# A mixture-of-experts layer in one program on eight cores: the router's gates computed for sixteen tiles at once, after the tile loop, instead of tile by tile inside it

### Which function is being tuned?

```python
h = _layernorm(x, axis=-1) * (1 + cb) + sb
# _L0_ffn_ref(h, ...):
x_norm = x / jnp.maximum(jnp.linalg.norm(x, axis=-1, keepdims=True), eps)
c_norm = centroids / jnp.maximum(jnp.linalg.norm(centroids, axis=-1, keepdims=True), eps)
cos_scores = jnp.einsum('bsd,ed->bse', x_norm, c_norm)
route_scores = jnp.einsum('bsd,ed->bse', x, w_route)
logits = cos_scores + route_scores
gates = _top_k_softmax(logits, TOP_K)        # softmax over the two largest of 8
h = jax.nn.gelu(jnp.einsum('bsd,edh->bseh', x, w1) + b1, approximate=False)
expert_out = jnp.einsum('bseh,ehd->bsed', h, w2) + b2
out = jnp.einsum('bse,bsed->bsd', gates, expert_out)
# and then
x = x + gb * out
```

### What was edited?

Inside the loop each tile now leaves only its sum of squares (one column of `r2_all`) and copies its two blocks of scores out of PSUM into `cos_all` and `route_all`. Everything from the norm to the gates is done once after the loop, on 128x128 values that hold eight experts of sixteen tiles, or on 128x16 values; the per-tile scalars are read as broadcast operands. The subtraction of the maximum becomes a VectorE operation of its own instead of the bias of the exponential. The transposes of the gates come in four rounds of four tiles, each with one copy of 8x512 by ScalarE, all through one PSUM bank. Two waits change: ScalarE's normalisation of a tile waits for the squares of the tile before, as VectorE's first pass does.

```diff
--- before.py
+++ after.py
@@ -1216,13 +1216,23 @@
     h2bf_buf = A.alloc("h2bf_buf", [128, D], BF16)
     h2st = [A.alloc(f"h2st{i}", [128, D], BF16) for i in range(2)]
     rowstE = A.alloc("rowstE", [1, D], F32)
-    logits_sb = A.alloc("logits_sb", [128, 8], F32)
-    cosv_sb = A.alloc("cosv_sb", [128, 8], F32)
-    gmask = A.alloc("gmask", [128, 8], F32)
-    gtub = A.alloc("gtub", [128, 8], F32)
-    gE = A.alloc("gE", [128, 8], F32)
-    gsm = {k: A.alloc(f"g_{k}", [128, 1], F32) for k in
-           ("m1", "negm1", "m2", "rsum", "rinv", "nrm", "lnn")}
+    cos_all = A.alloc("cos_all", [128, NEXP * NT_OWN], F32)
+    route_all = A.alloc("route_all", [128, NEXP * NT_OWN], F32)
+    u_all = A.alloc("u_all", [128, NEXP * NT_OWN], F32)
+    gtub_all = A.alloc("gtub_all", [128, NEXP * NT_OWN], F32)
+    gmask_all = A.alloc("gmask_all", [128, NEXP * NT_OWN], F32)
+    gE_all = A.alloc("gE_all", [128, NEXP * NT_OWN], F32)
+    g16 = {k: A.alloc(f"g16_{k}", [128, NT_OWN], F32) for k in
+           ("m1", "m2", "rsum", "rinv", "r2s")}
+
+    def bc16(a):
+        return bass.AP(a.tensor, a.offset, [[a.ap[0][0], 128], [1, 16], [0, 8]])
+
+    def c16(a):
+        return bass.AP(a.tensor, a.offset, [[a.ap[0][0], 128], [1, 16], [1, 1]])
+
+    def g3(a):
+        return a.rearrange("p (t e) -> p t e", t=16)
     assert A.off <= ck5 + 33 * 1024, f"5a scratch too big: {A.off - ck5}"
     A.off = ck5 + 33 * 1024
     w1_bf = A.alloc("w1_bf", [128, NEXP * 8 * DEXP], BF16)
@@ -1317,6 +1327,7 @@
                 s2E_ring[tt % 2][:, :], s_s2[tt, :, :]), LS2s[t % 2],
                 label=("s2e", t + 2))
         wdma("scalar", ("s2e", t))
+        waitr("scalar", SR2, t)
         E.op("scalar", lambda e, tt=t: e.activation(
             u3_buf[:, :], s2E_ring[tt % 2][:, :], AF.Identity,
             scale=stats_s2[:, 2 * tt:2 * tt + 1],
@@ -1324,7 +1335,7 @@
         E.wait("vector", SU3, SU3.n)
         if t == 0:
             E.wait("vector", REV, repl_e_done)
-        waitr("vector", SR2, 2 * t - 1)
+        waitr("vector", SR2, t)
         waitr("vector", SH2T, t)
         E.op("vector", lambda e: e.scalar_tensor_tensor(
             h1E_buf[:, :], u3_buf[:, :], 1.0, rs(1), ALU.mult, ALU.mult),
@@ -1334,22 +1345,9 @@
             h2bf_buf[:, :], h1E_buf[:, :], 1.0, rs(0), ALU.mult, ALU.add),
             inc=SH2.bump())
         E.wait("scalar", SH2, SH2.n)
-        E.op("scalar", lambda e: e.activation(u3_buf[:, :], h2bf_buf[:, :],
-                                              AF.Square,
-                                              accum_out=gsm["nrm"]),
-             inc=SR2.bump())
-        E.wait("scalar", SR2, SR2.n)
-        E.op("scalar", lambda e: e.activation(gsm["lnn"], gsm["nrm"], AF.Ln),
-             inc=SR2.bump())
-        E.wait("scalar", SR2, SR2.n)
-        E.op("scalar", lambda e: e.activation(gsm["nrm"], gsm["lnn"], AF.Exp,
-                                              scale=0.5), inc=SR2.bump())
-        E.wait("vector", SR2, SR2.n)
-        E.op("vector", lambda e: e.tensor_scalar_max(gsm["nrm"], gsm["nrm"],
-                                                     1e-12), inc=SR2.bump())
-        E.wait("vector", SR2, SR2.n)
-        E.op("vector", lambda e, tt=t: e.reciprocal(r2_all[:, tt:tt + 1],
-                                                    gsm["nrm"]), inc=SR2.bump())
+        E.op("scalar", lambda e, tt=t: e.activation(
+            u3_buf[:, :], h2bf_buf[:, :], AF.Square,
+            accum_out=r2_all[:, tt:tt + 1]), inc=SR2.bump())
         E.wait("tensor", SH2, SH2.n)
         waitr("tensor", SH2E, t - 1)
         for c in range(8):
@@ -1376,59 +1374,83 @@
                 wrT_bf[:, kk * 8:(kk + 1) * 8], start=(kk == 0), stop=(kk == 7)),
                 inc=SLG.bump() if k == 7 else None)
         E.wait("vector", SLG, SLG.n)
-        E.wait("vector", SR2, SR2.n)
-        E.op("vector", lambda e, tt=t: e.tensor_scalar(
-            cosv_sb[:, :], bf(2)[:, 0:8], r2_all[:, tt:tt + 1], None, ALU.mult),
-            inc=SGA.bump())
-        E.wait("vector", SGA, SGA.n)
-        E.op("vector", lambda e: e.tensor_add(logits_sb[:, :], cosv_sb[:, :],
-                                              bf(2)[:, 256:264]),
-             inc=SLGE.bump())
-        E.wait("vector", SLGE, SLGE.n)
-        E.op("vector", lambda e: e.reduce_max(gsm["m1"], logits_sb[:, :],
-                                              axis=AX.X), inc=SGA.bump())
-        E.wait("vector", SGA, SGA.n)
-        E.op("vector", lambda e: e.tensor_scalar(gsm["negm1"], gsm["m1"], -1.0,
-                                                 None, ALU.mult))
-        E.op("vector", lambda e: e.tensor_scalar(gmask[:, :], logits_sb[:, :],
-                                                 gsm["m1"], None, ALU.is_ge),
-             inc=SGA.bump())
-        E.wait("vector", SGA, SGA.n)
-        E.op("vector", lambda e: e.scalar_tensor_tensor(
-            gtub[:, :], gmask[:, :], -1e30, logits_sb[:, :], ALU.mult, ALU.add),
-            inc=SGA.bump())
-        E.wait("vector", SGA, SGA.n)
-        E.op("vector", lambda e: e.reduce_max(gsm["m2"], gtub[:, :], axis=AX.X),
-             inc=SGA.bump())
-        E.wait("scalar", SGA, SGA.n)
-        E.op("scalar", lambda e: e.activation(gE[:, :], logits_sb[:, :], AF.Exp,
-                                              bias=gsm["negm1"]),
-             inc=SGA.bump())
-        E.wait("vector", SGA, SGA.n)
-        E.op("vector", lambda e: e.tensor_scalar(gmask[:, :], logits_sb[:, :],
-                                                 gsm["m2"], None, ALU.is_ge),
-             inc=SGA.bump())
-        E.wait("vector", SGA, SGA.n)
-        E.op("vector", lambda e: e.tensor_mul(gE[:, :], gE[:, :], gmask[:, :]),
-             inc=SGA.bump())
-        E.wait("vector", SGA, SGA.n)
-        E.op("vector", lambda e: e.reduce_sum(gsm["rsum"], gE[:, :], axis=AX.X),
-             inc=SGA.bump())
-        E.wait("vector", SGA, SGA.n)
-        E.op("vector", lambda e: e.reciprocal(gsm["rinv"], gsm["rsum"]),
-             inc=SGA.bump())
-        E.wait("vector", SGA, SGA.n)
-        E.op("vector", lambda e, tt=t: e.tensor_scalar(
-            gates[:, tt * 8:(tt + 1) * 8], gE[:, :], gsm["rinv"], None,
-            ALU.mult), inc=SGDONE.bump())
-        E.wait("tensor", SGDONE, SGDONE.n)
-        waitr("tensor", SGT, 2 * t)
-        E.op("tensor", lambda e, tt=t: e.transpose(
-            bf(3)[0:8, 0:128], gates[:, tt * 8:(tt + 1) * 8], ident32[:, :]),
-            inc=SGT.bump())
+        E.op("vector", lambda e, tt=t: e.tensor_copy(
+            cos_all[:, tt * 8:(tt + 1) * 8], bf(2)[:, 0:8]))
+        E.op("vector", lambda e, tt=t: e.tensor_copy(
+            route_all[:, tt * 8:(tt + 1) * 8], bf(2)[:, 256:264]),
+            inc=SLGE.bump())
+
+    def rtg(eng="vector"):
+        E.wait(eng, SGA, SGA.n)
+
+    E.wait("scalar", SR2, SR2.n)
+    E.op("scalar", lambda e: e.activation(g16["m1"], r2_all[:, 0:NT_OWN],
+                                          AF.Ln), inc=SGA.bump())
+    rtg("scalar")
+    E.op("scalar", lambda e: e.activation(g16["r2s"], g16["m1"], AF.Exp,
+                                          scale=0.5), inc=SGA.bump())
+    rtg()
+    E.op("vector", lambda e: e.tensor_scalar_max(g16["r2s"], g16["r2s"],
+                                                 1e-12), inc=SGA.bump())
+    rtg()
+    E.op("vector", lambda e: e.reciprocal(g16["rinv"], g16["r2s"]),
+         inc=SGA.bump())
+    rtg()
+    E.wait("vector", SLGE, SLGE.n)
+    E.op("vector", lambda e: e.tensor_tensor(
+        g3(cos_all), g3(cos_all), bc16(g16["rinv"]), ALU.mult),
+        inc=SGA.bump())
+    rtg()
+    E.op("vector", lambda e: e.tensor_add(cos_all[:, :], cos_all[:, :],
+                                          route_all[:, :]), inc=SGA.bump())
+    rtg()
+    E.op("vector", lambda e: e.reduce_max(c16(g16["m1"]), g3(cos_all),
+                                          axis=AX.X), inc=SGA.bump())
+    rtg()
+    E.op("vector", lambda e: e.tensor_tensor(
+        g3(u_all), g3(cos_all), bc16(g16["m1"]), ALU.subtract),
+        inc=SGA.bump())
+    E.op("vector", lambda e: e.tensor_tensor(
+        g3(gmask_all), g3(cos_all), bc16(g16["m1"]), ALU.is_ge),
+        inc=SGA.bump())
+    rtg("scalar")
+    E.op("scalar", lambda e: e.activation(gE_all[:, :], u_all[:, :], AF.Exp),
+         inc=SGA.bump())
+    rtg()
+    E.op("vector", lambda e: e.scalar_tensor_tensor(
+        gtub_all[:, :], gmask_all[:, :], -1e30, cos_all[:, :],
+        ALU.mult, ALU.add), inc=SGA.bump())
+    rtg()
+    E.op("vector", lambda e: e.reduce_max(c16(g16["m2"]), g3(gtub_all),
+                                          axis=AX.X), inc=SGA.bump())
+    rtg()
+    E.op("vector", lambda e: e.tensor_tensor(
+        g3(gmask_all), g3(cos_all), bc16(g16["m2"]), ALU.is_ge),
+        inc=SGA.bump())
+    rtg()
+    E.op("vector", lambda e: e.tensor_mul(gE_all[:, :], gE_all[:, :],
+                                          gmask_all[:, :]), inc=SGA.bump())
```

(22 more changed lines are left out.)

### What did one profiled run look like?

The page is one execution under the profiler, slowest core; times in us unless marked ns, Lnnn a source line. Parts: engine busy times, 40 slices in busy tenths (PEclk is TensorE's granted clock), DMA queues, the critical chain, the costliest instruction groups (busy, mean ns, idle before and its releaser), DMA issues.

```text
span 3165.5 us, 32931 instructions; the slowest of 8 cores (3134.8 to 3165.5 us)
## 1 busy us (share of the span) xinstructions
PE 1806.6 (57%) x10437; PEld 924.1 (29%) x10437; DVE 927.0 (29%) x2186; ACT 735.3 (23%) x1633; POOL 34.9 (1%) x68
## 2 busy tenths in 40 slices
PE   0503462564566666663357777776000119999999
PEld 0101120222333333331235555553000114444443
DVE  3234314223344444433221111111223441112111
ACT  0102322322222223221022222222001222222222
POOL 0000000000000000001200000000000000000000
PEclk9756785776555555556768888887555559999999
DMA  8151111122422222216641111001562111001000
GB/s 282 39 180 52 68 53 60 60 74 67 120 69 85 80 81 80 67 48 181 191 119 40 41 41 41 34 27 47 159 187 98 60 56 45 34 34 50 35 34 30
DMA packets 107766, 249.40 MB, mean 79 GB/s; under 512 B 29865, under 2 KB 44337, under 8 KB 105550
## 3 DMA queue, kind: packets, MB, share of 16 engines
q1 hardware_dynamic: 74544, 170.20, 17.7%
q10 hardware_dynamic: 27938, 60.33, 4.9%
q0 software_dynamic: 5120, 16.78, 1.6%
HBM read 186.95 MB, written 60.32 MB: 78 GB/s over the span
## 4 chain that ended last, share of the span: by engine, by line
PE 48%; DVE 19%; DMA 15%; ACT 8%; issue 8%; ACTq 1%; DVEq 1%; SPq 0%; PEldq 0%; PEld 0%; POOLq 0%
PE bank L1503 7%; PE bank L1122 6%; PE bank L1143 6%; PE bank L1517 5%; DMA arena<-w_in 5%; PE bank L651 4%; DMA arena<-wfc2T 4%; PE bank L920 3%; PE bank L826 3%; PE bank L876 3%; DMA arena<-wmod 2%; PE bank L679 2%; ACT arena L241 2%; DVE arena L857 2%; DMA arena<-wqkvT 1%
## 5 line engine op out<-in xcount | busy, mean ns | idle before, releaser
L1143 PE MATMUL bank<-arena 128*128 128x256 bf16 x2048 | 286.6, 288 | 183.6 <-DVE arena L1056 107.2
L1143 PEld LDWEIGHTS bank<-arena 128*128 128x128 bf16 x2048 | 209.3, 103 | 273.7 <-issue 193.5
L1122 PE MATMUL bank<-arena 128*128 128x512 bf16 x1024 | 270.1, 388 | 9.1 <-ACT arena L1151 9.1
L1517 PE MATMUL bank<-arena 128*128 128x512 bf16 x1024 | 244.5, 382 | 3.3 <-DMA arena<-s_h2T 3.3
L1503 PE MATMUL bank<-arena 128*128 128x512 bf16 x1024 | 239.3, 379 | 0.0
L1151 ACT ACTIVATE arena<-bank,arena 128x256 bf16<-128x256 f32 x256 | 120.4, 473 | 420.6 <-PE bank L1143 420.5
L633 PE MATMUL bank<-ident_bf,arena 128*128 128x128 bf16 x144 | 18.2, 306 | 349.7 <-DVE arena L627 349.7
L826 PE MATMUL bank<-ident_bf,arena 128*128 128x128 bf16 x768 | 127.7, 304 | 121.3 <-ACT arena L889 121.1
L241 ACT ACTIVATE arena<-arena 128x1024 f32<-128x1024 f32 x68 | 71.6, 1053 | 488.6 <-DVE arena L948 276.6
L1356 PE MATMUL bank<-ident_bf,arena 128*128 128x128 bf16 x128 | 16.2, 307 | 272.3 <-DVE arena L1333 272.3
L1530 DVE TENSOR_SCALAR arena<-arena 128x512 bf16<-128x512 f32 x128 | 62.3, 486 | 369.5 <-ACT arena L1526 369.5
(11 more groups left out here) (161 smaller groups left out, 2122.7 us busy)
## 6 DMA issues: line engine op xcount, KB each, us to landing
arena<-wmod SPq DMA_DIRECT2D x16, 1536.0 KB, 8.3
arena<-x_ext SPq DMA_DIRECT2D x34, 512.0 KB, 5.0
arena<-wfc2T POOLq DMA_DIRECT2D x64, 256.0 KB, 4.3
arena<-wfc1T SPq DMA_DIRECT2D x64, 256.0 KB, 4.5
arena<-w_in SPq DMA_DIRECT2D x64, 256.0 KB, 2.7
arena<-w_in SPq DMA_DIRECT2D x32, 512.0 KB, 4.7
arena<-s_s SPq DMA_DIRECT2D x32, 512.0 KB, 5.0
arena<-wqkvT SPq DMA_DIRECT2D x16, 768.0 KB, 5.8
```

What stands on the lines that cost most here:

```text
L1122: st=tT_r[mu % 2]: e.matmul(bf(b)[:, :], st[:, l * 128:(l + 1) * 128], wfc2_bf[:, mm * 1024 + nn * 512: mm * 1024 + nn * 512 + 512], start ...
L1143: e.matmul(bf(b)[:, 0:256], wfc1_bf[:, kk * DFF + mm * 128: kk * DFF + mm * 128 + 128], zt[:, kk * 256:(kk + 1) * 256], start=(kk == 0), s ...
L1517: e.matmul(bf(b)[:, :], ht[:, ts(kk, 128)], w1_bf[:, (ee * 8 + kk) * 512:(ee * 8 + kk) * 512 + 512], start=(kk == 0), stop=False))
```

### How fast was the old version?

| what | before |
|---|---|
| time, median of 3 runs | 3161.25 us (3156.61 to 3165.97) |
| time of the profiled execution | 3167.29 us |
| span of its slowest core | 3165.5 us |
| spans of the eight cores | 3134.8 to 3165.5 us |
| busy: PE, DVE, ACT | 57%, 29%, 23% |

### What did the forecast say?

Latency was taken to bound the router's tiles, each one dependent chain: 15 x 6.6 + 7.5 + 6.2 + 9.8 = 122.5 us in place of 202, about 80 us less, giving 3081 us, between 3068 and 3098.

### Faster or slower?

The changed kernel takes 3079.32 us (median of 8 runs, 3072.01 to 3082.63) and the kernel before, in runs beside it, 3159.34 us. The medians lie 80.0 us apart. The prediction was 3081 us, in a range of 3068 to 3098.

A forecast was written before the change was run, and what follows sets the result against it.

The forecast's parts named there:

- The norm: Between the transposes and their copy: logarithm, exponential, maximum and reciprocal removed; the copy can start at 2499.05 instead of 2500.02.
- ScalarE's order: In the tile loop: ScalarE's program order keeps the next tile from starting before this tile's gates are transposed; cycle 12.60 us.
- fifteen cycles: Tile loop, from one normalisation to the next: the cycle becomes 6.6 us instead of 12.60, entered as 15 x 6.6.
- last tile, to its copied scores: End of the loop: the last tile's score matmuls and two copies of the scores end near 7.5 us.
- gates of all tiles, to their transposes: After the loop: fourteen dependent steps on 128 columns at an estimated 0.44 us each, 6.2 us.
- four rounds of transposes and copies: After the loop: per round four transposes (4 x 0.37 us), one copy (0.6) and two hand-overs, about 2.4 us; 9.8 in all.
- The score matmuls and the two copies: In each tile: they end near 7.5 us, ahead of VectorE's next pass at 8.0, and stay hidden.
- The 202 us: Tile loop of the kernel before: sixteen tiles at 12.60 us each, with nothing else running beside them.
- The way to a slower kernel: Expert stage: a clock lower by a fifth after a shorter idle stretch adds some 130 us, about 3210 us; chance 0.015.

### Why was the prediction right?

**The main cause.** Each tile of the router was one chain of dependent steps, and sixteen such chains stood end to end. The change shortened the chain from 12.73 to 6.82 us a tile and added one batch of gates at the end. The stage, from its first normalisation to the experts' first matmul, fell from 206.6 to 125.6 us on the median core, and this 81.0 us accounts for the measured 80.0 us. Fifteen cycles gave back 88.7 us (191.0 against 102.3), and what follows the start of the last normalisation took 7.7 us more (23.3 against 15.6). The forecast was about 80 us less and 3081 us; 3079.32 us was measured.

**What the 5.9 us of a cycle were.** Two kernels in between, one built from either end, divide them up; the middle step is the difference of these two, and the shares hold for the steps in this order, since no run freed VectorE's stream alone:

| kernel | cycle, us | what the step took away |
|---|---|---|
| before | 12.73 | |
| before, with the next tile's normalisation issued ahead of this tile's gate work on ScalarE | 10.18 | 2.55: ScalarE's program order |
| change, with the norm's four steps put back into the loop | 7.77 | 2.41: the gates in VectorE's stream |
| change | 6.82 | 0.95: the norm in front of the copy |

**The norm.** The prediction said that the norm's logarithm, exponential, maximum and reciprocal delayed the copy of the transposes, and that without them the copy could follow after 0.2 us. With the norm put back alone the gap was 1.16 us and the stage 14.7 us longer; without it the gap is 0.25 us. Right.

**ScalarE's order.** The prediction blamed ScalarE's program order for holding the next tile until the gates were transposed. This was half of it. With that order alone changed, and no instruction taken away, the kernel took 3121.05 us and not the 3080 us that this reading would give: VectorE's first pass of the next tile was still queued behind the tile's last gate operation and began 0.02 us after it. The sum was not hurt, since the change takes the gates out of both streams at once.

**The batch at the end.** It is cheap because sixteen chains became one. With the gates computed behind the loop but tile by tile, the stage grew by 45.3 us; a chain of 128x8 operations took about 3.5 us, sixteen of them with the last transpose and its copy 57.6 us, and the batch 12.2 us (from its first multiplication at 2503.64 to its last copy's end at 2515.80). An operation that takes the whole 128x128 lasts 0.29 us; the same kinds of operation on 128x8 lasted 0.16 to 0.23 us, so that sixteen times the columns cost 0.06 to 0.13 us more. The Trainium skill, page "VectorE: DVE Perf Modes", section "The TRN2 errata", says that operations reading SBUF pay a fixed latency per instruction, which one large tile pays once and many small tiles pay each; these durations agree.

**The terms of the sum.** It came out at 122.5 us for the stage's work, and 122.6 us were measured (2393.24 to 2515.80). That it fits this closely is luck, because errors cancelled:

| term | forecast, us | measured, us |
|---|---|---|
| fifteen cycles | 15 x 6.6 = 99.0 | 102.3 |
| last tile, to its copied scores | 7.5 | 7.4 |
| gates of all tiles, to their transposes | 6.2 | 5.6 |
| four rounds of transposes and copies | 9.8 | 7.2 |

The cycle was taken 0.2 us too short. The forecast counted 0.25 us ahead of the transposes, as seen before, but only 0.19 us after them, and it set the next normalisation 0.45 us behind the copy where 0.56 us passed. With the waits that are already met placed ahead of the blocking ones the cycle came down to 6.44 us, below the forecast; so queued waits are part of these hand-overs. The score matmuls and the two copies were put at 7.5 us, hidden ahead of VectorE's next pass at 8.0; they ended at 7.4, and the pass began at 8.3. The rounds were taken too long: four transposes of gates in a row take 1.01 us together and not four times 0.37 us, so each after the first adds only 0.21 us, and a whole round took 1.84 us where 2.4 was forecast. The 202 us set down for the kernel before were 203.7 us (2404.62 to 2608.27), since its fifteen cycles took 12.73 us on average and not the 12.60 of the tile shown.

**The way to a slower kernel.** The prediction gave 0.015 to a kernel that ends slower, because the expert stage might lose TensorE's clock behind a shorter idle stretch. It did not: granted clock 1.00 and 519.7 us of busy TensorE, before and after.

### What carries over to other kernels?

When a loop over tiles is one dependent chain, cost it by the hand-overs from the first step of a tile to the first step of the next, and look in every engine's stream for what must pass ahead of the next tile: moving work ahead on one engine gains only up to the next engine's queue. Small work that nothing in the loop needs is worth taking out if it is batched as well; here taking it out unbatched would have given back 45 of 81 us. Where an instruction waits for several semaphores, put those that are long met first and the one that blocks last; on VectorE each wait left behind it cost 0.07 us here.

### What did the runs show that was not expected?

Waits that were already met cost time on the path when they stand behind the one that blocks: moving five of them ahead, in three places, took 0.12 to 0.14 us off each hand-over and 0.38 us, 6%, off the cycle. The chain of waits shows each as an instruction of its own, on the line of the kernel's helper that issues a wait (L52). Between ScalarE's normalisation, which ends at 2483.20, and VectorE's first pass, which begins at 2483.44, the changed kernel has three:

```profile
2483.24 0.02 DVEq L52
...
2483.31 0.02 DVEq L52
...
2483.38 0.02 DVEq L52
```

With the two waits that are already met put ahead of the one for the normalisation, one is left between the two (2460.96 and 2461.06):

```profile
2461.00 0.02 DVEq L52
```

On VectorE a wait begins 0.07 us after the one before it, and two of them are the 0.14 us between the two kernels. The Trainium skill, page "Perfetto Trace Analysis", section "Per-instruction lifecycle: what the profiler-reported window actually captures", says that the time of a semaphore wait is not in the profile's window of an instruction; the trace agrees, since VectorE's first pass lasts 1.23 us with the waits in either order and only the idle time ahead of it changes (0.88 us against 0.74 us). The same page, section "Identifying Dependency Chains", says that further wait conditions may be put into instructions of their own ahead of the one that needs them; the rows of L52 are such instructions, here three for the three waits that the kernel asks for ahead of that pass.
